# First head's value product moved ahead of the query projection in an attention and expert layer

### What does this kernel compute?

```python
q = einsum('qdh,bcd->bhcq', Q, x) * sq          # k and v likewise
att = einsum('bhcq,bhCq->bhcC', q, k) / d_query
p = softmax(where(causal, att, -inf))
z = einsum('dvh,bhcv->bcd', W, einsum('bhcC,bhCv->bhcv', p, v)) * c
x = layernorm(x + z)
# then eight relu experts on every row, the two best mixed by their gates
x = layernorm(x + sum_of_top2_experts(x))
```

### What was edited?

In both engines' fixed orders two neighbours trade places. On TensorE the value products of the first head of the pair two slots back, `values(s - 2, 0)`, come directly behind the first piece of the scores, and the projection of the next pair's queries behind them. On VectorE the division of these products by their row sums, `norm(s - 2, 0)`, comes ahead of the query's low part. The order on ScalarE, GpSimd and the DMA queue stays as it was.

```diff
 # VectorE
+                    if s >= 3:
+                        norm(s - 2, 0)
                     for use in q_uses(s):
                         low(use)
-                    if s >= 3:
-                        norm(s - 2, 0)
 # TensorE
                     scores(s, 0)
+                    if s >= 3:
+                        values(s - 2, 0)
                     for use in q_uses(s):
                         give(use)
-                    if s >= 3:
-                        values(s - 2, 0)
```

### What did one profiled run look like?

The page is one execution under the profiler, slowest core; times in us unless marked ns, Lnnn a source line. Parts: engine busy times, 40 slices in busy tenths (PEclk is TensorE's granted clock), DMA queues, the critical chain, the costliest instruction groups (busy, mean ns, idle before and its releaser), DMA issues. The chain is left out here.

```text
span 435.2 us, 11512 instructions
## 1 busy us (share of the span) xinstructions
PE 401.6 (92%) x4308; PEld 308.4 (71%) x4308; DVE 334.5 (77%) x754; ACT 291.1 (67%) x554; POOL 301.7 (69%) x290
## 2 busy tenths in 40 slices
PE   7987997999999799999899999999797997999992
PEld 7765775777777577777577777778475785887881
DVE  1687777788888798888869888888836677687774
ACT  3497785888888488888758798889742443534440
POOL 2167574788767479997838997889993446838582
PEclk9999898999999899999969999999989999999997
DMA  7239766669998689997937988899895122232421
GB/s 178 65 57 154 148 128 124 117 128 169 153 168 146 120 122 170 173 172 152 192 71 143 171 159 162 158 189 162 179 167 162 50 82 75 90 107 84 112 73 49
DMA packets 178710, 57.43 MB, mean 132 GB/s; under 512 B 167040, under 2 KB 174208, under 8 KB 178464
## 3 DMA queue, kind: packets, MB, share of 16 engines
q1 hardware_dynamic: 178512, 56.12, 67.1%
q10 hardware_dynamic: 144, 0.59, 0.6%
HBM read 13.64 MB, written 1.11 MB: 34 GB/s over the span
## 5 line engine op out<-in xcount | busy, mean ns | idle before, releaser
L625 ACT ACTIVATE p<-ps_s,top 128x128 f32<-128x128 f32 (+3 forms) x256 | 117.5, 532 | 38.0 <-DVE top L839 37.8
L474 POOL TENSOR_TENSOR ph<-p,ph 128x896 f16<-128x896 f32 x64 | 121.4, 1897 | 24.9 <-ACT ph L640 20.0
L834 DVE TENSOR_REDUCE top_raw<-ps_s 128x2 f32<-128x256 f32 (+3 forms) x128 | 102.0, 818 | 32.2 <-PE ps_s L1092 32.1
L1087 PE MATMUL ps_s<-kt,qt 64*128 64x128 f32 (+3 forms) x768 | 92.3, 353 | 1.3 <-ACT p L625 0.7
L1087 PEld LDWEIGHTS ps_s<-kt,qt 64*128 64x128 f32 x768 | 58.4, 189 | 29.2 <-issue 11.6
L730 ACT ACTIVATE qt<-ps_s 128x512 fp32r<-128x512 f32 x64 | 38.2, 598 | 58.3 <-PE ps_s L334 58.1
L1114 PE MATMUL ps_y<-v,p_t 128*128 128x66 f16 x640 | 67.1, 197 | 5.7 <-DMA p_t<-ph 3.0
L1114 PEld LDWEIGHTS ps_y<-v,p_t 128*128 128x128 f16 x640 | 58.5, 99 | 17.7 <-issue 11.4
L1115 PE MATMUL ps_y<-v,p_t 128*128 128x64 f16 x640 | 66.5, 195 | 0.0
L1116 PE MATMUL ps_y<-v,p_t 128*128 128x66 f16 x640 | 66.4, 196 | 0.0
L470 POOL CAST ph<-p 128x512 f16<-128x512 f32 x64 | 39.0, 610 | 38.4 <-ACT p L625 38.4
(11 more groups left out here) (155 smaller groups left out, 763.6 us busy)
## 6 DMA issues: line engine op xcount, KB each, us to landing
c_row<-c_rows SPq DMA_DIRECT2D x32, 256.0 KB, 3.2
x_nat<-in_L_attn_x_dram SPq DMA_DIRECT2D x4, 256.0 KB, 3.4
p_t<-ph SPq DMA_TRANSPOSE x64, 5.1
w_raw<-in_L_ffn_W_dram SPq DMA_DIRECT2D x8, 128.0 KB, 2.8
out_dram<-x SPq DMA_DIRECT2D x3, 256.0 KB, 3.6
q_raw<-in_L_attn_Q_dram ACTq DMA_DIRECT2D x1, 512.0 KB, 5.8
k_raw<-in_L_attn_K_dram SPq DMA_DIRECT2D x1, 512.0 KB, 7.7
v_raw<-in_L_attn_V_dram SPq DMA_DIRECT2D x1, 512.0 KB, 5.1
```

Of the source, the lines that this page charges most:

```text
L474: pool.tensor_tensor(ph[:, n % 2, h, 1, cols], p[:, n % 2, h, cols], ph[:, n % 2, h, 0, cols], ALU.subtract).then_inc(lo_23, 1)
L625: nc.scalar.activation(p[:, n % 2, h, Q_AT[q]:Q_AT[q] + w], ps_s[:, (3 * n + k) % 2, h, S_AT[q]:S_AT[q] + w], ACT.Exp, bias=top[:, n % 2, ...
L834: nc.vector.tensor_reduce(top_raw[:, n % 2, q, :, 0], ps_s[:, (3 * n + k) % 2, :, S_AT[q]:S_AT[q] + w], AX.X, ALU.max, negate=True).then_i ...
L1087: nc.tensor.matmul(banks[h][:, S_AT[q]:S_AT[q] + w], qt[rows[h], n % 2, a, q * P:w], kt[rows[h], n % 2, c, 0:w], start=i == 0, stop=False)
```

### How long did it take before?

| quantity | value |
|---|---|
| time, median of 3 | 440.63 us (436.11 to 441.99) |
| time of the profiled execution | 437.08 us |
| its span | 435.2 us |
| granted TensorE clock, mean | 0.966 |
| TensorE matmul busy | 401.6 us, 92% |
| VectorE busy | 334.5 us, 77% |
| GpSimd busy | 301.7 us, 69% |
| ScalarE busy | 291.1 us, 67% |

### What happened to the run time?

Run time went up by 3.7%.

| | before | after |
|---|---|---|
| time, median | 438.37 us (4 runs, 434.67 to 441.99) | 450.40 us (4 runs, 449.94 to 452.59) |
| profiled execution | 437.08 us | 449.94 us |
| its span | 435.2 us | 448.0 us |
| attention, start of slot 3 to the first expert's eviction | 264.9 us | 276.4 us |

The ratio is 1.037, with a 95% interval of 1.031 to 1.043: slower. (The ratio compares undisturbed executions only and so lies above that of the medians.) The last row comes from the timelines: 47.49 to 312.41 us before, 46.96 to 323.35 after. 11.5 us of the span's 12.8 lie in these slots.

A forecast was written before the change was run, and what follows sets the result against it. The prediction took a ring closing over VectorE to set the attention slot's length, with ScalarE's chain nearly level; 20 slots at 1.0 us, six at 0.5 and three at nothing added 23 us to 440.6, giving 463 us, 452 to 471.

The forecast's parts named there:

- The chain: Attention slot: query projection 1.0 us later moves ScalarE's exponentials, `yt_hi` and VectorE's `yt_lo` back by about 1.0 us.
- VectorE gains nothing by dividing earlier: VectorE in the attention slot: the earlier division brings no gain, as there was no idle time there to fill.
- the next slot's scores follow the key's low part: End of the slot's chain: third maxima, key's low part and next slot's scores all move by about 1.0 us.
- The sum: Attention slots with moved products, 29 in all: 20 + 3 = 23 us added to 440.6 us.
- 20 slots at 1.0 us: About 20 of the 29 attention slots with moved products: each 1.0 us longer, 20 us together.
- wait for the low part of the key, in 20 of about 23 slots: TensorE at the start of a slot: its first scores wait for VectorE's low part of the key.
- six with layer-norm statistics at 0.5: Six attention slots where VectorE has layer-norm statistics besides: each 0.5 us longer, 3 us together.
- three with the next element's bound at nothing: Three attention slots where VectorE makes the next batch element's bound: no time added.
- The way to the other side: ScalarE's delay mostly absorbed, earlier value products take a wait off TensorE: near 441 us; chance within 2% 0.09.

### Why the prediction had the direction and too large a size

**The main cause of the loss**: the query projection comes 0.9 us later, ScalarE's fixed order passes this on to the high part of the turned outputs, and VectorE and in the end TensorE wait; a plain attention slot, one that turns neither the input nor the attention output of a batch element, grows from 8.48 to 8.96 us. The 23 plain slots together grew by 10.7 of the 12.8 us by which the profiled span grew. That the delay goes this way is shown by undoing it: with ScalarE taking that high part ahead of the fp16 split, in the plain slots only, and the value products left in their new place, the plain slot fell to 8.73 us, and the time from 1.037 times that of the kernel before to 1.025, which is some 5 us.

**The chain was right.** The prediction followed it as: query projection 1.0 us later, exponentials later, high part of the turned outputs (`yt_hi`) later, their low part (`yt_lo`) later. The projection came 0.9 us later, `yt_lo` 0.88 us later within the slot, and VectorE's wait for `yt_hi` grew from 3.0 to 16.8 us between 100 and 300 us. It also said that VectorE gains nothing by dividing earlier: with the old order of VectorE put back, the time was 449.9 us against 450.4.

**The step that failed was the one behind it: that the next slot's scores follow the key's low part, so that 1.0 us there is 1.0 us of the slot.** The sum took 20 slots at 1.0 us; most plain slots lost 0.49. The prediction read that the scores "wait for the low part of the key, in 20 of about 23 slots"; the row it went by shows 0.36 us of idle time. Those waits stand on the row of the weight loads, which run beside the matmuls. TensorE's matmul row had no gap at that place: in one slot of the kernel before, the key's low part was done at 192.46 us, and TensorE was at the projection of the values until 192.88. So the 0.36 us that the row of the weight loads has there, up to 192.81, only began when the key's low part was done. Before the change the slot's 8.48 us were TensorE's own work, and the chain over VectorE had some 0.4 us of slack. This too is shown: a delay of about 0.27 us, made by moving only three tenths of the value products, left the slot at 8.48 us; 0.54 us cost 0.13, and 0.9 us cost 0.49.

**Behind this chain lies a second one, which the prediction did not follow.** The key projection fills the PSUM bank of the query projection, which VectorE frees when it takes the query's low part, and TensorE now waits 0.25 us ahead of it. In the changed kernel this is a part of the 0.49 us but, by the timelines, no cause of its own: the chain from the value products over the query projection, ScalarE and VectorE to the next scores passes it by, and without it TensorE would wait the longer for the key's low part. With six tenths of the products moved, the slot lost 0.13 us without any wait for that bank. It counts where the first chain is shortened: with ScalarE taking `yt_hi` ahead of the split, the slot stayed 0.25 us above its old 8.48. No run took the wait for the bank away by itself.

**The terms of the sum.** 20 slots at 1.0 us, six with layer-norm statistics at 0.5 and three with the next element's bound at nothing were 23 us (on 440.6 us that is 463.6, where the prediction has 463.5). Of the 20, 17 are plain slots; with the six they make the 23 that grew by 10.7 us together. That the six came near 0.5 is chance: they lost what the other plain slots lost, so their statistics did not shield them. The other three of the 20, in which the attention output of a batch element is turned, grew from 9.29, 9.30 and 9.56 us to 10.16 each, 2.3 together. The three with the bound went from 41.8 us together to 40.3, a difference of their own, told below under the hardware. 10.7 + 2.3 - 1.5 are the 11.5 us by which the slots grew. So 463 us was too high: the measured 450.4 lies 1.6 us below the low end of 452, and the ratio is 1.037 where 463 to 440.6 would be 1.051. (2.2 us of the distance are the start of the sum: 440.6 us was the median of three runs, and four put it at 438.4.) The way to the other side, that ScalarE's delay is absorbed, came true in part: some 0.4 us of 0.9 were.

### What carries over to other kernels?

Before a delay is put into the sum in full, ask of the engine at the end of the chain whether it was really idle there: look at the matmul row, not at the weight-load row, and compare the end of what it waits for with the end of its own work before it. Such a chain has a threshold; moving a part of the work shows it directly, and the slot's period in the trace shows it far more sharply than the total time. And read the totals of an experiment by stage: letting ScalarE take the high part of the turned outputs ahead of the split in every slot of the changed kernel left the time where it was (449.3 against 450.4 us), since one kind of slot gained what another lost.

### What did the runs show of the hardware?

**A tiny VectorE instruction can be held up by GpSimd.** `v_bound`, the bound that VectorE makes for the next batch element in three of the slots, has two elements in a partition. It took 0.16 us each time in the kernel before with ScalarE taking the high part of the turned outputs ahead of the split, where no GpSimd operation was under way. In the kernels in which it began during GpSimd's subtraction of 1.64 us it took 0.99 to 1.54 us, and ended with that subtraction each time, within 0.02 us (217.97 and 217.96 us in the kernel before, 225.89 and 225.88 in the changed one). Both of its inputs lie in SBUF. The Trainium skill, "SBUF — State Buffer", section "SBUF: two separate sides", says that a VectorE operation with two SBUF inputs and a GpSimd operation that reads SBUF contend for one pair of ports, which whoever starts first keeps for the whole instruction; the trace agrees, by these ends.

**Such a hold-up can be paid again on TensorE.** In the third of these slots in the kernel before, TensorE stood still for 2.28 us, to the end of the hold-up; the granted clock fell from 1.00 to 0.50 within that time, at 217.5 us, and stayed there to past 224 us, and the key projection took 1.63 us instead of 0.93. With the hold-up gone, in the kernel before with ScalarE's order exchanged, the gap was 0.96 us and the clock stayed at 1.00. 0.50 is the lower of the two levels, 1.2 of 2.4 GHz, that the Trainium skill names in "TensorE: Matmul & The Clock Gate", "Part 1: The HAM clock gate"; the trace agrees, with 0.50 and 1.00 as the levels here. The longer gaps (3.8 us) and the matmuls at the lower clock (5.8 us) cost 9.7 us in the three slots, about all that the exchange gained: with it the kernel before took 0.980 of its time, in a span shorter by 9.0 us. The length of the gap alone does not decide: in the changed kernel a gap of 2.67 us left the clock at 1.00 (the slot of 12.44 us), and one of 2.68 came with 0.88 as the mean over its slot (13.88 us). Why was not tried. The 1.5 us by which these three slots are shorter in the changed kernel are 2.9 us less of matmul time (31.7 us busy against 34.5), less 1.3 us of longer gaps (8.0 against 6.7).
